# Attention kernel: causal mask of the one-head maxima in VectorE's maximum pass, low halves of q and k on GpSimd, stage borders reordered

### What does this kernel compute?

```python
x = x + 0.5 * ffn(layernorm(x), Wr, br, W1, b1, W2, b2)
x = x + attn(layernorm(x), Wqkv, Wo)
x = x + 0.5 * ffn(layernorm(x), Wr, br, W1, b1, W2, b2)

# ffn
_, idx = top_k(x[:, 0, :] @ Wr + br, 2)
h = gelu(einsum('bsd,bkde->bkse', x, W1[idx]) + b1[idx])
o = einsum('bkse,bkef->bksf', h, W2[idx]) + b2[idx]      # the sum over k, halved
# attn
q, k, v = split(x @ Wqkv.T)                              # 16 heads of 16
q = cos * q + rotate_half(q) * sin;  k = cos * k + rotate_half(k) * sin
scores = where(causal, q @ k.T / 4, -inf)
out = softmax(scores) @ v;  return out @ Wo.T
```

### What was edited?

For products 0 to 7 of a slot the masking product is dropped. VectorE's maximum is no longer a reduction of the bank: `tensor_tensor_reduce` adds a table from SBUF (`over`, zeros with -1e30 above the diagonal in its last 128 columns), writes the sum back to the bank and takes its maximum. Products 8 to 10 are as before. The four low halves of q and k of a sample move from VectorE (slots 1 and 2, after maxima 0 and 3) to GpSimd (slots 1 and 2, one before a pair of turns and one after the slot's masks). At the borders, waits come later (tables, the routing of the last samples), two loads of x come earlier, the fourth input buffer becomes attention's, and three products of the last feed-forward stage are placed between those of an attention slot.

```diff
@@ gpsimd, slot
+        def rope_low(n, t):
+            pool.wait_ge(qk_hi, 4 * n.b + t + 1)
+            wait(pool, q_written if t < 2 else k_written, 32 * n.b)
+            nc.gpsimd.tensor_tensor(qk.lo[:, t, :], rotated[t % 2][:], qk.hi[:, t, :], ALU.subtract).then_inc(qk_lo, 1)
...
             if group(G - 2):
                 pool.wait_ge(exp_done, 10 * (G - 2) + 4)
                 mask(G, 0, probs[:, 0:4, 0:P], (4,))
+            if g in (1, 2) and sample(s + 1):
+                rope_low(s + 1, 2 * (g - 1))
             if g < 2 and sample(s + 1):
                 rope(s + 1, 2 * g)
...
                 mask(G, 3, probs[:, 8:10, :].rearrange("p c (a n) -> p (c a) n", a=2)[:, :, 0:P], (4,))
+            if g in (1, 2) and sample(s + 1):
+                rope_low(s + 1, 2 * (g - 1) + 1)
             if g < 2 and sample(s + 1):
                 rope(s + 1, 2 * g + 1)
@@ vector, maxima
-            if n < 4:
-                o_ap, i_ap = out[:, n, 3:4], bank[:]
-            elif n < 8:
-                o_ap, i_ap = out[:, n - 4, 2:3], bank[:, 0:3 * P]
-            elif n < 10:
+            if n < 8:
+                i = 3 - n // 4
+                w = (i + 1) * P
+                nc.vector.tensor_tensor_reduce(out=bank[:, 0:w], in0=bank[:, 0:w], in1=over[:, T - w:T], scale=1.0, scalar=LOWEST,
+                                               op0=ALU.add, op1=ALU.max, accum_out=out[:, n % 4, i:i + 1]).then_inc(max_done, 1)
+                return
+            if n < 10:
@@ vector, slot
-                if g in (1, 2) and sample(s + 1) and n in (0, 3):
-                    rope_low(s + 1, 2 * (g - 1) + (n == 3))
@@ tensor, max_scores
+            if n < 8:
+                nc.tensor.matmul(bank[:, 0:w], q_stack[s.par][rows, j + n % 4, i * P:(i + 1) * P],
+                                 k_stack[s.par][rows, j + n % 4, 0:w], start=True, stop=True).then_inc(mx_done, 1)
+                return
@@ the order at the last border: sync, then tensor
             at.slot(over, 1)
+            f2.load_x(2)
+            f2.load_x(3)
             f2.second_ahead()
...
-            at.slot(over, 0)
-            f2.times_w1(0, range(3))
-            at.slot(over, 1)
+            at.slot(over, 0, w1_between)
+            at.slot(over, 1, turns_between)
             f2.times_w1(0, range(3, 4))
-            f2.transposes(1)
```

More of the change, by code:

```diff
@@ L30 @@
 HALF = 0.5
+LOWEST = -3.0e38
 HP = P // 2
@@ L142, in __init__ @@
         self.row, self.row_n = sb("row", [B, D], F32), sb("row_n", [B, D], F32)
+        self.at_x = sb("at_x", [P, NT, D], F32)
         self.ones = sb("ones", [H // 2, T], F16)
@@ L166, in of_last_ffn @@
         rows = lambda pair: pair.rearrange("p a (b d) -> p (a b) d", d=D)
-        x = [self.x[0], self.x[1], self.late_x[0], self.late_x[1]]
+        x = [self.x[0], self.x[1], self.late_x[0], self.at_x]
         xT = [self.xT0, Split(s0[:, 4:6, :], s0[:, 6:8, :])]
@@ L352, in load_x @@
                 sp.wait_ge(before.stored[s % 2], 16 * (s // 2 + 1))
-                if s in (2, 3):
-                    sp.wait_ge(before.stored[s % 2], 16 * (B // 2))
+                if s == 2:
+                    sp.wait_ge(before.stored[0], 16 * (B // 2))
+                if s == 3:
+                    sp.wait_ge(before.xn_done, NT * B)
             sp.dma_start(x[s % NX][:].rearrange("p t d -> p (t d)"), src_v[s]).then_inc(x_loaded[s % NX], 16)
@@ L482, in norm @@
             pool.wait_ge(rstd_done, s + 1)
+            if before and s == 1:
+                pool.wait_ge(before.max_done, 44 * B)
             pool.sem_inc(norm_starts, 1)
@@ L652, in route_logits @@
             pe.wait_ge(r_Tcopied, 2 * k + 1)
+            if k:
+                pe.wait_ge(xT_lo, NC * (route_at(k) + 1))
             pe.wait_ge(wr_loaded, 32)
@@ L665, in transposes @@
             wait(pe, xT_lo, NC * s)
-            for k in range(len(batches)):
+            if s == 0:
+                pe.wait_ge(r_Tcopied, 2)
+            for k in range(1, len(batches)):
                 if s == route_at(k):
+                    pe.wait_ge(r_Tcopied, 2 * k + 1)
+                if s == route_at(k) + 1:
                     pe.wait_ge(r_Tcopied, 2 * k + 2)
@@ L733, in route_at @@
     def route_at(k):
-        return 0 if k == 0 else SECOND_ROUTING + 2
+        return 0 if k == 0 else SECOND_ROUTING + 4
     own = Phase(sync=sync, gpsimd=gpsimd, vector=vector, scalar=scalar, tensor=tensor)
-    own.stored, own.xT_lo, own.gelu_done, own.out_done = stored, xT_lo, gelu_done, out_done
+    own.stored, own.xT_lo, own.gelu_done, own.out_done, own.xT_done = stored, xT_lo, gelu_done, out_done, xT_done
     return own
@@ L748, in attention @@
     q_stack, k_stack, v, qk, (swapped, by_cos, by_sin, rotated), ones = mem.of_attention()
-    x = sb("x", [P, NT, D], F32)
+    x = mem.at_x
     xn = sb("xn", [P, NT, D], F32)
@@ L758, in attention @@
     probs, on, res = mem.probs, mem.on, mem.late_x
+    over = mem.xn[1][:].rearrange("p t d -> p (t d)")[:, 0:T]
     o32 = sb("o32", [P, T], F32)
@@ L780, in attention @@
     rows_set = [sem(f"rows_set{i}") for i in range(2)]
+    over_zeroed, over_done = sem("over_zeroed"), sem("over_done")
     src_v = src.rearrange("b (t p) d -> b p t d", p=P)
@@ L893, in start @@
             nc.gpsimd.memset(ones, 1.0).then_inc(ones_made, 1)
-            pool.wait_ge(tables_loaded, 32)
         def mask(G, at, ap, dims):
@@ L904, in rope @@
             pool.wait_ge(rope_in, idx + 1)
+            if idx == 0:
+                pool.wait_ge(tables_loaded, 32)
             nc.gpsimd.tensor_tensor(by_sin[t % 2][:], swapped[t % 2][:], sin_t[:], ALU.mult).then_inc(sin_done, 1)
@@ L909, in rope @@
             nc.gpsimd.tensor_tensor(rotated[t % 2][:], by_cos[t % 2][:], by_sin[t % 2][:], ALU.add).then_inc(rope_done, 1)
+        def rope_low(n, t):
+            pool.wait_ge(qk_hi, 4 * n.b + t + 1)
+            wait(pool, q_written if t < 2 else k_written, 32 * n.b)
+            nc.gpsimd.tensor_tensor(qk.lo[:, t, :], rotated[t % 2][:], qk.hi[:, t, :], ALU.subtract).then_inc(qk_lo, 1)
         def slot(s, g):
             G = 4 * s.b + g
+            if G == -1:
+                pool.wait_ge(first.xT_done, NC * B)
+                nc.gpsimd.memset(over, 0.0).then_inc(over_zeroed, 1)
+                pool.wait_ge(over_zeroed, 1)
+                nc.gpsimd.affine_select(out=over[:, T - P:T], in_=over[:, T - P:T], compare_op=ALU.is_ge, fill=-1e30,
+                                        base=0, pattern=[[-1, P]], channel_multiplier=1).then_inc(over_done, 1)
             if group(G - 2):
@@ L943, in start @@
             nc.vector.memset(v[0], 1.0).then_inc(consts_set, 1)
-            dve.wait_ge(tables_loaded, 32)
             dve.wait_ge(consts_set, 1)
@@ L949, in begin_rope @@
             dve.wait_ge(qk_done, idx + 1)
+            if idx == 0:
+                dve.wait_ge(tables_loaded, 32)
             wait(dve, rope_done, idx - 1)
@@ L953, in begin_rope @@
             nc.vector.stream_shuffle(swapped[t % 2][:], x_ps[t % 2][:], [i ^ 1 for i in range(32)]).then_inc(rope_in, 1)
[L955 to L959, removed]
         def maxima(s, g, n):
@@ L963, in maxima @@
             dve.wait_ge(mx_done, 11 * G + n + 1)
+            if G == 0 and n == 0:
+                dve.wait_ge(over_done, 1)
             if n == 0:
@@ L1252, in project_o, with slot @@
                 ins.then_inc(o_done, 1)
-        def slot(s, g):
+        def slot(s, g, between=None):
             G = 4 * s.b + g
@@ L1265, in slot @@
             for n in range(11):
+                if between:
+                    between(n)
                 if run and n < 10:
@@ L1299, in attention @@
     own.st_done, own.pv_done, own.qk_lo, own.k_written = st_done, pv_done, qk_lo, k_written
-    own.max_done, own.on_done = max_done, on_done
+    own.max_done, own.on_done, own.xn_done = max_done, on_done, xn_done
     own.res_done, own.exp_done, own.mt_copied = res_done, exp_done, mt_copied
@@ L1353, in _ @@
                     at.start()
-                if s == B - 1:
-                    f1.store(B - 2)
                 lead_in(at, s)
+            f1.store(B - 2)
             f1.store(B - 1)
@@ L1371, in _ @@
             at.slot(over, 1)
+            f2.load_x(2)
+            f2.load_x(3)
             f2.second_ahead()
             at.slot(over, 2)
-            f2.load_x(2)
             at.slot(over, 3)
             at.slot(over + 1, 0)
-            f2.load_x(3)
             at.finish()
@@ L1381, in _ @@
                 f2.step(s)
-                if s == SECOND_ROUTING:
+                if s == SECOND_ROUTING + 5:
                     f2.routes(1)
@@ L1408, in _ @@
             at.slot(end, 2)
+            at.slot(end, 3)
             f2.norm(1)
-            at.slot(end, 3)
             at.slot(over, 0)
@@ L1419, in _ @@
                 f2.step(s)
-                if s == SECOND_ROUTING:
+                if s == SECOND_ROUTING + 1:
                     f2.route(1)
@@ L1461, in _ @@
```

(17 more changed lines are left out.)

### What does the profiler show before the change?

One profiled execution on the slowest core, in us unless ns is written; L12 is line 12 of the kernel. 1 busy time (PEld: TensorE's weight loads), 2 busy tenths in 40 slices (PEclk: granted clock), 3 DMA queues, 4 the chain that ended last, 5 costly groups with the idle time before them and its releaser, 6 DMA issues. The chain is left out here.

```text
span 2318.0 us, 53405 instructions
## 1 busy us (share of the span) xinstructions
PE 2144.1 (92%) x18194; PEld 1161.3 (50%) x18194; DVE 1918.2 (83%) x3973; ACT 1357.1 (59%) x2568; POOL 1297.5 (56%) x1460
## 2 busy tenths in 40 slices
PE   5999999889999999999999999999999987999999
PEld 2666665434444444444444444444444434666666
DVE  6777778688999899899989988998999855777776
ACT  3545554266666666666766666666666554455553
POOL 6666667354555455455545544554555435666664
PEclk9999999799999999999999999999999998999999
DMA  6666665444445445444544444444445422566665
GB/s 205 205 200 197 200 213 174 109 85 88 96 96 100 93 93 97 88 92 96 101 92 96 93 96 92 93 97 88 98 95 101 103 74 89 180 204 203 204 205 165
DMA packets 280391, 295.32 MB, mean 127 GB/s; under 512 B 45784, under 2 KB 263224, under 8 KB 280120
## 3 DMA queue, kind: packets, MB, share of 16 engines
q1 hardware_dynamic: 280120, 291.90, 49.8%
HBM read 140.08 MB, written 83.89 MB: 97 GB/s over the span
## 5 line engine op out<-in xcount | busy, mean ns | idle before, releaser
L1045 ACT ACTIVATE probs<-bank 128x512 f32<-128x512 f32 x1280 | 748.3, 604 | 471.9 <-PE bank L1153 465.4
L978 DVE TENSOR_REDUCE at_mx<-bank 128x1 f32<-128x512 f32 (+3 forms) x1408 | 838.4, 633 | 141.6 <-PE bank L1135 141.6
L899 POOL TENSOR_SCALAR_AFFINE_SELECT probs<-probs 128x512 f32<-128x512 f32 x512 | 319.0, 635 | 681.4 <-ACT probs L1045 677.8
L1153 PE MATMUL bank<-stacks 49*128 49x512 f16 (+3 forms) x2048 | 459.9, 302 | 73.3 <-ACT probs L1045 70.9
L1130 PE MATMUL bank<-stacks 48*128 48x512 f16 (+3 forms) x2048 | 495.2, 304 | 24.2 <-DVE at_mx L978 16.7
L1153 PEld LDWEIGHTS bank<-stacks 49*128 49x128 f16 x2048 | 135.7, 94 | 462.0 <-ACT probs L1045 338.7
L1135 PE MATMUL bank<-mask,turn 64*128 64x128 bf16 (+2 forms) x1408 | 343.5, 244 | 0.0
L622 ACT ACTIVATE turned<-bank,b1s 128x512 f32<-128x512 f32 x128 | 88.1, 688 | 189.1 <-PE bank L698 187.2
L698 PE MATMUL bank<-stacks 128*128 128x512 f16 x768 | 177.7, 389 | 22.6 <-DVE stacks L562 20.6
L1130 PEld LDWEIGHTS bank<-stacks 48*128 48x128 f16 x2048 | 158.5, 94 | 73.1 <-DVE at_mx L978 46.9
L905 POOL TENSOR_TENSOR turned<-turned,at_sin 128x512 f32<-128x512 f32 x128 | 176.5, 1379 | 33.0 <-DVE turned L953 33.0
(11 more groups left out here) (135 smaller groups left out, 4294.1 us busy)
## 6 DMA issues: line engine op xcount, KB each, us to landing
stacks<-qk_image SPq DMA_DIRECT2D x384, 128.0 KB, 4.5
qk_image<-v_qk SPq DMA_DIRECT2D x128, 256.0 KB, 3.5
stacks<-w_hi SPq DMA_DIRECT2D x192, 128.0 KB, 3.6
stacks<-w_lo SPq DMA_DIRECT2D x192, 128.0 KB, 3.8
b2s<-in_b SPq DMA_DIRECT2D x128, 128.0 KB, 3.7
after_ffn<-probs SPq DMA_DIRECT2D x32, 512.0 KB, 6.5
at_x<-after_ffn SPq DMA_DIRECT2D x32, 512.0 KB, 4.1
late_x<-after_ffn SPq DMA_DIRECT2D x32, 512.0 KB, 4.6
```

The lines of the kernel that those rows point to most:

```text
L899: nc.gpsimd.affine_select(out=ap, in_=ap, compare_op=ALU.is_ge, fill=0.0, base=0, pattern=[[0, d] for d in dims] + [[1, P]], channel_multi ...
L978: nc.vector.tensor_reduce(o_ap, i_ap, AX_X, ALU.max).then_inc(max_done, 1)
L1045: nc.scalar.activation(probs[:, c, :], st_ps[c % 2][:], ACT.Exp, scale=DH ** -0.5).then_inc(exp_done, 1)
L1153: ins = nc.tensor.matmul(bank[:, col:col + T - q0], k_stack[ss.par][rows, j + ha, kt * P:(kt + 1) * P], q_stack[ss.par][rows, j + ha, q0:T ...
```

### What were the times without the change?

| what | value |
| --- | --- |
| median of 3 runs | 2317.75 us |
| the profiled execution, its time | 2319.83 us |
| its span, mean granted clock | 2318.0 us, 0.983 |
| busy: TensorE, VectorE, ScalarE, GpSimd | 92%, 83%, 59%, 56% |
| GpSimd, one 128x512 float32 tensor_tensor | 1379 and 1407 ns (mean) |
| image of q and k: issue to landing | 3.5 us (median) |
| stacks from the image, six transfers: issue to landing | 4.5 us (median) |

### What happened to the run time?

Change in run time: +0.82%.

The changed kernel takes 2339.07 us, the median of 9 runs, against 2318.44 us before, also 9 runs, in the same sessions. The ratio is 1.0082, with a 95% interval from 1.0060 to 1.0104. Its profiled execution has a span of 2332.9 us, 14.9 more than before.

What follows compares the result with a forecast made beforehand. VectorE, with 41.0 us of work, was to bound an attention sample at about 42; 2.4 us a sample over 31 samples (75 us) plus 8 us from the borders took 2317.75 to 2235 us, range 2180 to 2305.

Steps and rivals of the forecast that it cites:

- TensorE's sum: In attention: dropping 32 masking products takes 7.0 us a sample from TensorE's 42.9, leaving 36.0 of work.
- VectorE's sum: In attention: 41.2 us a sample, less 3.4 for low halves, plus 3.2 for handing out the accumulator, gives 41.0.
- The stacks' chain: After slot 2's last mask: low half 1.4, image 3.5, read issue 3.3, landing 4.5 us; slot 3 gains little.
- The rival: In VectorE's maximum pass: 0.25 us more each for writing back to PSUM, about 2360 us; chance of slower 0.10.
- The borders: At the closer borders, where slices show TensorE at 7 and 8 tenths: some 8 us gained.

### Why was the prediction wrong?

**The main cause.** The change was to make the kernel 3.6% faster and made it 0.8% slower, because the last of the four low halves of q and k moved from VectorE, where it stood behind maximum 3 of slot 2, to GpSimd behind the last mask of that slot. With all else as in the changed kernel and only this one operation back on VectorE the kernel took 2305.0 us, with all four back 2299.75, and with all four on GpSimd 2339.07. The low half feeds the image of k, the image feeds the stacks, and the next sample's first product waits for the stacks. TensorE's weight load stood idle there for 29.0 us in 1000 us of attention, 1.3 us a sample, where there had been no wait for the stacks before. That is as much as the samples differ by: 46.4 us with the four low halves on GpSimd and 45.1 with them on VectorE, all else equal.

**TensorE's sum was the step that failed first.** The prediction took 7.0 us a sample from TensorE, 32 masking products at their mean duration of 217 ns. The durations overlap, as the trace of the kernel before shows:

```profile
1034.69 0.22 PE L1153 MATMUL bank<-stacks 49*128 49x128 f16 x1
1034.70 0.22 PE L1135 MATMUL bank<-mask,turn 64*128 64x128 bf16 x1
1034.85 0.65 PE L1223 MATMUL bank<-ident,at_o 128*128 128x128 f32 x4
...
1036.26 0.22 PE L1153 MATMUL bank<-stacks 49*128 49x128 f16 x1
1036.26 0.22 PE L1135 MATMUL bank<-mask,turn 64*128 64x128 bf16 x1
1036.31 0.32 PE L1153 MATMUL bank<-stacks 49*128 49x384 f16 x1
1036.32 0.32 PE L1130 MATMUL bank<-stacks 48*128 48x384 f16 x1
```

In these rows the next product starts 0.05 or 0.15 us after the masking product (L1135), not 0.22, and both masking products started together with a score product of the same size (L1153), on the other half of the rows. The Trainium skill says that tiles of the array work independently and can load and multiply in parallel (TensorEngine Tiling (Array Packing), Key Properties), and these rows agree: two products of 128 columns start at 1036.26 both. By measurement, taking the masking products out alone (with VectorE's new pass for them) brought a sample from 45.38 to 45.06 us, and TensorE's busy time from 42.9 to 42.1, 0.8 us and not 7.0. Even a step of 0.15 us would be 4.8 us for 32 products; that only 0.8 went fits a step that the score product beside it needs anyway, which no run took apart further.

**VectorE's sum came out right by luck, and bounded nothing.** The prediction had 41.0 us of VectorE's work a sample: 41.2 less 3.4 for the low halves, and 3.2 more for handing out the accumulator, 0.1 us in each of 32 passes. The trace has 874.03 us over 21.55 samples, 40.6. But both terms were off. Between a kernel with only the border part of the change and one with VectorE's new pass as well, VectorE's busy time a sample went from 41.1 to 41.9 us: the pass costs 0.8 us and not 3.2, 0.025 us each. Moving the four low halves away then brought it from 41.9 to 40.6 us: 1.3 us and not 3.4. Some 1.0 us of what is missing stands in one small sum of VectorE's that became slower (last section). And a lighter VectorE set no shorter sample: with three of the four low halves on GpSimd it is busy 41.0 us in place of 41.9, and the sample takes 45.1 to 45.2 us either way.

**The stacks' chain was seen, and given the wrong role.** The prediction named the low half behind the last mask of slot 2, and summed the way from that mask's end to the landing of the reads at 12.7 us. The trace has 12.7 us from there (1022.29) to the next sample's first maximum (1034.95). That too is partly luck: low half, image and issue of the reads took 7.2 us in place of 8.2, and what follows 5.4 in place of 4.5. What the prediction missed is where that mask then stands. GpSimd reached the masks behind a low half and a late norm, so its last mask ended 1.2 us after slot 3's first maximum, where it had ended 0.8 us ahead of it. The chain starts 2.0 us later in the sample. Slot 3 grew from 11.7 to 13.9 us, 0.7 of it by the new pass (it lasts 12.45 us in the changed kernel with all low halves back on VectorE) and 1.4 by the late chain. The three other slots together gave 1.1 us, with or without the low halves on GpSimd (33.7 us before, 32.6 with them on VectorE, 32.5 with them on GpSimd). The prediction let this chain reduce a gain in slot 3; it had to be set against a sample that gains almost nothing elsewhere.

**The rival wasn't it either.** The way to a slower kernel that the prediction gave, 0.25 us more for each pass because it writes its sum back to PSUM, didn't come about: by VectorE's busy time it was 0.025 us, and the kernel with the pass and the borders, and without the moved low halves, is 1.1% faster than before.

**The borders were mis-sized, on the low side.** They were taken for 8 us. The border part alone gave 0.9926 of the time before, 18 us by the medians. In the traces the last maximum is 412.2 us from the end with the borders alone and 424.2 before (12.0 us), and the first comes at 425.4 in place of 432.1 (6.7 us).

In sum, by the ratios of the runs to the kernel before: borders -0.7%, the new pass about -0.3% (the intervals of the two runs overlap), the four low halves on GpSimd +1.9%, which makes the measured +0.8%.

### What carries over to other kernels?

Price a product that is to go by the step from its start to the next one, and ask what starts together with it: here its listed duration, times its count, was eight times what taking it out saved. Idle time that a trace shows for a weight load and for its product can be one wait; add the two only if they don't overlap. When an operation moves to an idler engine, look up who reads its result and where it will stand in the new engine's order: here three of four moved at no cost clear of noise and the fourth, with a memory round trip behind it, cost more than all else brought. An idle share of 40% on an in-order engine doesn't mean that it has a free place at the right moment; ahead of the masks the same operation only delayed the norm.

### What did the runs show of the hardware that was not expected?

A tiny operation of VectorE can last as long as one of GpSimd. The sum over four columns of the statistics, two inputs in SBUF, took 165 ns before and 1200 ns with the low halves on GpSimd, once a sample. The changed kernel, VectorE and then GpSimd:

```profile
1012.64 1.20 DVE L111 TENSOR_TENSOR at_pair<-at_stats 128x4 f32<-128x4 f32 x1
```

```profile
1012.55 1.26 POOL L924 TENSOR_TENSOR turned<-turned 128x512 f32<-128x512 f32 x1
```

It ends at 1013.84, just behind GpSimd's operation at 1013.81. In the kernel before GpSimd is idle when this sum runs (1009.42 us, between 1008.62 and 1010.59). The Trainium skill says of the port pair that both engines use that it is an exclusive lock, which a VectorE operation with two SBUF inputs also needs against a GpSimd operation that reads SBUF (SBUF — State Buffer, section "SBUF: two separate sides"), and these rows agree. It isn't the cause of the loss: with three low halves on GpSimd the same sum still took 1121 ns, and the kernel was 0.9% faster than before. The other way round, GpSimd's own turns of q and k fell from 1379 and 1407 ns to 1277 and 1276 ns when VectorE no longer made its low halves, which have two SBUF inputs.

The read of an accumulator is listed with 142 ns, but where VectorE has work waiting, the next operation starts together with it (1010.55 both) or up to 0.08 us behind it (1004.85 and 1004.93), so that it costs far less than it lasts:

```profile
1010.55 0.14 DVE L1000 DVE_READ_ACCUMULATOR2_ANT at_mx<- 128x1 f32 x1
1010.55 0.73 DVE L1000 CUSTOM_DVE_ANT_0 bank<-bank,xn 128x512 f32<-128x512 f32 x1
```
